# Last stage of a routed feed-forward kernel: upper halves loaded per chunk, two additions in a row, stores issued by ScalarE

**Profile.** How to read it: one execution, slowest core, us unless ns; L and a number is a source line. 1 busy time by engine, 2 the same in 40 slices (tenths; PEclk the granted TensorE clock), 3 DMA queues, 4 the chain that set the end, 5 groups by cost and what they waited for, 6 DMA issues and landing times.

```text
span 476.3 us, 14073 instructions
## 1 busy us (share of the span) xinstructions
PE 417.4 (88%) x4464; PEld 327.3 (69%) x4502; DVE 328.5 (69%) x1128; ACT 308.4 (65%) x890; POOL 259.5 (54%) x314
## 2 busy tenths in 40 slices
PE   2988799999999999999999998648999999999900
PEld 2554466666676666666666666547999999999900
DVE  3898365868788888788887987663655654554563
ACT  2677889889898888898888988362334334334300
POOL 5456842434368286584673844774556555555520
PEclk9999899999999999999999999777999999999975
DMA  4439300000000000000000000123333333232569
GB/s 132 129 90 276 121 1 3 2 2 1 3 20 30 1 31 18 13 30 6 24 24 6 31 14 32 54 86 90 93 106 93 93 100 102 76 92 74 154 178 294
DMA packets 43140, 32.43 MB, mean 68 GB/s; under 512 B 4465, under 2 KB 38770, under 8 KB 43106
## 3 DMA queue, kind: packets, MB, share of 16 engines
q1 hardware_dynamic: 38530, 22.30, 17.1%
q0 software_dynamic: 4576, 9.71, 5.9%
HBM read 18.50 MB, written 13.50 MB: 67 GB/s over the span
## 4 chain that ended last, share of the span: by engine, by line
PE 76%; DVE 8%; issue 4%; ACT 4%; DMA 3%; POOL 1%; SPq 1%; DVEq 0%; POOLq 0%; ACTq 0%
PE bank L1045 14%; PE bank L1172 13%; PE bank L1033 12%; PE bank L1023 12%; PE bank L1163 11%; PE bank L1019 5%; PE bank L1148 2%; ACT probs L536 2%; PE bank L1060 2%; DMA halves<-probs,ids 2%; PE bank L1053 2%; DVE rows_sb L645 1%; DMA KT<-halves 1%; SPq L323 1%; PE bank L1062 1%
## 5 line engine op out<-in xcount | busy, mean ns | idle before, releaser
L536 ACT ACTIVATE probs<-bank,nmax 128x128 f32<-128x128 f32 x512 | 143.8, 396 | 22.8 <-DVE nmax L683 22.8
L683 DVE TENSOR_REDUCE nmax<-bank 128x4 f32<-128x512 f32 x128 | 82.9, 686 | 37.7 <-PE bank L1023 34.8
L480 POOL DMA_INDIRECT halves<-probs,ids x75 | 72.6, 968 | 60.2 <-DVE probs L943 46.2
L617 ACT ACTIVATE rows_sb<-bank 128x384 f32<-128x384 f32 x100 | 49.1, 491 | 84.1 <-PE bank L1163 81.9
L415 POOL DMA_INDIRECT records<-record,places x64 | 63.3, 988 | 48.0 <-DVE places L807 32.0
L559 ACT COPY probsT<-bank 128x512 f32<-128x512 f32 x128 | 75.7, 619 | 7.7 <-PE bank L1033 6.1
L1172 PE MATMUL bank<-KT,rows_sb 128*128 128x128 f32 x600 | 71.1, 275 | 0.0
L1033 PE MATMUL bank<-ident,probs 128*128 128x128 f32 x512 | 71.0, 282 | 0.0
L1172 PEld LDWEIGHTS bank<-KT,rows_sb 128*128 128x128 f32 x600 | 69.0, 192 | 0.0
L1033 PEld LDWEIGHTS bank<-ident,probs 128*128 128x128 f32 x512 | 55.8, 142 | 17.9 <-issue 17.9
L1023 PE MATMUL bank<-Kx,Qx 32*128 32x512 f32 x384 | 61.8, 425 | 0.9
(11 more groups left out here) (164 smaller groups left out, 614.8 us busy)
## 6 DMA issues: line engine op xcount, KB each, us to landing
w_raw<-records SPq DMA_DIRECT2D x26, 207.0 KB
x_all<-in_x SPq DMA_DIRECT2D x8, 256.0 KB, 2.8
rows_sb<-in_ctx SPq DMA_DIRECT2D x8, 256.0 KB, 3.1
down_raw<-in_L_ffn_expert_down SPq DMA_DIRECT2D x1, 2048.0 KB, 15.8
QT<-halves SPq DMA_DIRECT2D x8, 256.0 KB, 5.7
KT<-halves SPq DMA_DIRECT2D x8, 256.0 KB, 5.1
out<-x_all SPq DMA_DIRECT2D x8, 256.0 KB, 4.3
records<-pad_rec SPq DMA_DIRECT2D x8, 207.0 KB, 2.9
```

Of the source, the lines that this page charges most:

```text
L480: nc.gpsimd.indirect_dma_start(halves[:, :], bass.IndirectOffsetOnAxis(ids[:, part:part + 1].bitcast(U32), 0), y[:, part, :], None).then_i ...
L536: e = nc.scalar.activation(probs[:, p, h], bank[g][:, (h - HG * g) * P:(h - HG * g + 1) * P], ACT.Exp, bias=nmax[:, p, h:h + 1])
L683: nc.vector.tensor_reduce(nmax[:, p, HG * g:HG * g + HG], bank[g][:].rearrange("p (h k) -> p h k", h=HG), AX.X, ALU.max, negate=True).then ...
```

**Old kernel.**

- median of 3 runs: 481.87 us (478.87 to 482.27)
- profiled execution, its own time: 479.37 us
- span of the profiled execution: 476.3 us
- busy: TensorE, VectorE, ScalarE, GpSimd: 88%, 69%, 65%, 54%
- granted TensorE clock, 450 to 455 us / 460 us to the end: 1.00 / 0.50 of full
- last stage: TensorE busy after 455 us: 0.00 us

**Task.**

```python
x = x + tanh(g_xattn) * attention(layernorm(x), ctx, ctx, Wq, bq, Wk, bk, Wv, bv, Wo, bo)   # 16 heads, causal
h = layernorm(x).reshape(4096, 128)
probs = softmax(h @ router_w + router_b)
top_w, top_idx = top_k(probs, 2)
comb = sum(top_w[..., None] * one_hot(top_idx, 8), axis=1)
output = 0
for e in range(8):
    output = output + comb[:, e:e+1] * (gelu(h @ expert_up[e].T) @ expert_down[e].T)
x = x + tanh(g_ffn) * output
```

**Modification.** The count of the last expert's records is kept after every chunk (8 further entries in `count`), and turned into a number of turns by the instructions that already did so for the 8 experts. SyncE loads a chunk's upper half when that many turns of the last expert have been scattered. VectorE adds lower and upper half of a chunk one after the other, then goes to the next chunk. The stores are issued on ScalarE's queue. VectorE has one more instruction, and one more wait, for each chunk that is routed.

```diff
-        count = sb("count", [1, NE])
+        count = sb("count", [1, NE + NC])
...
             for c in range(NC):
                 sp.dma_start(lows[:, CH * c:CH * c + CH], sums[0, :, CH * c:CH * c + CH]).then_inc(low_in[c], 16)
+            for c in range(NC):
+                t = sp.value_load(turns[0:1, NE + c:NE + c + 1], min_val=1, max_val=MOST_TURNS)
+                for part in range(PARTS):
+                    sp.wait_ge(added[part], (before_last + t) * 16 + ADDED0)
+                sp.dma_start(highs[:, CH * c:CH * c + CH], sums[1, :, CH * c:CH * c + CH]).then_inc(high_in[c], 16)
             for part in range(PARTS):
                 sp.wait_ge(added[part], done * 16 + ADDED0)
-            for c in range(NC):
-                sp.dma_start(highs[:, CH * c:CH * c + CH], sums[1, :, CH * c:CH * c + CH]).then_inc(high_in[c], 16)
-            for c in range(NC):
-                sp.wait_ge(final_ok, c + 1)
-                sp.dma_start(out[0:ROWS, :].rearrange("(b s) d -> s b d", s=P)[:, CH * c:CH * c + CH],
-                             x_all[:, CH * c:CH * c + CH, :]).then_inc(rows_in, 16)
...
+            for c in range(NC):
+                act.wait_ge(final_ok, c + 1)
+                act.dma_start(out[0:ROWS, :].rearrange("(b s) d -> s b d", s=P)[:, CH * c:CH * c + CH],
+                              x_all[:, CH * c:CH * c + CH, :]).then_inc(rows_in, 16)
...
-            def place_rows(turn):
+            def place_rows(turn, c):
                 chain.step(nc.vector.tensor_tensor(place[:], place[:], sel[:], ALU.mult))
+                dve.wait_ge(place_read, c + 2)
+                chain.step(nc.vector.tensor_scalar(count[:, bass.ds(c + NE, 1)], next_at[0:1, NE - 1:NE],
+                                                   float((NE - 1) * ROOM), None, ALU.subtract))
...
             for c in range(NC):
                 at = slice(CH * c, CH * c + CH)
                 dve.wait_ge(low_in[c], 16)
                 nc.vector.tensor_tensor(x_all[:, at], x_all[:, at], lows[:, at], ALU.add).then_inc(low_added, 1)
-            dve.wait_ge(low_added, NC)
-            for c in range(NC):
-                at = slice(CH * c, CH * c + CH)
+                dve.wait_ge(low_added, c + 1)
                 dve.wait_ge(high_in[c], 16)
                 nc.vector.tensor_tensor(x_all[:, at], x_all[:, at], highs[:, at], ALU.add).then_inc(final_ok, 1)
```

More of the change, by code:

```diff
@@ L60 @@
 CHUNK_STEPS = 8
-BODY_STEPS = 82
+BODY_STEPS = 84
 SENT0 = 16
@@ L195, in flamingo_block @@
         end_at = late_row[:, 0:0 + NE].bitcast(I32)
[L196 to L199, removed]
+        turns_i = late_row[:, NE:NE + NE + NC].bitcast(I32)
+        turns = late_row[:, NE + NE + NC:NE + NE + NC + NE + NC].bitcast(I32)
+        parts_i = late_row[:, NE + NE + NC + NE + NC:NE + NE + NC + NE + NC + NE + NC].bitcast(I32)
+        block_late = late_row[:, NE + NE + NC + NE + NC + NE + NC:NE + NE + NC + NE + NC + NE + NC + MOST_TURNS].bitcast(I32)
         blk = w_raw[:].rearrange("p a b -> p (a b)")[:, 0:PARTS * REC].rearrange("p (a c) -> p a c", a=PARTS)
@@ L833, in step @@
                 if places_due and j == 3:
-                    place_rows(1 - turn)
+                    place_rows(1 - turn, placed)
                 if routes and j == (3 if ends else 4):
@@ L874, in _ @@
             take_places(NC - 2)
-            place_rows(0)
+            place_rows(0, NC - 2)
             chain.step(nc.vector.tensor_scalar(block_late[:], block_ends[:], next_at[0:1, 0:1], None, ALU.is_gt))
@@ L889, in _ @@
             take_places(NC - 1)
-            place_rows(1)
+            place_rows(1, NC - 1)
             dve.wait_ge(place_read, NC + 1)
-            chain.step(nc.vector.tensor_tensor(count[:], next_at[0:1, :], room_at[0:1, :], ALU.subtract))
+            chain.step(nc.vector.tensor_tensor(count[:, 0:NE], next_at[0:1, :], room_at[0:1, :], ALU.subtract))
             chain.step(nc.vector.tensor_copy(end_at[:], next_at[0:1, :]))
```

**Forecast.** VectorE's additions were taken as the limit: 2.1 us from their earlier end and 1.2 us from the last store, against 0.3 us of added instructions, gave 3 us less, rounded a little up, for 478.3 us (474.5 to 482.0).

**Effect.** The edit saved 0.7% of the run time.

The changed kernel takes 476.75 us (median of 14 runs, 474.70 to 480.35), the kernel before 481.05 us (14 runs, 478.87 to 482.53). The ratio is 0.993 with a 95% interval from 0.991 to 0.9949: 3.4 us less (0.7%), or 2.5 to 4.3 us; the two medians lie 4.3 us apart, at the edge of that. The spans of the two profiled executions, 475.0 and 476.3 us, lie nearer together, because the changed one was already about 3 us behind where the change begins: the first `place_s`, which follows the first added instruction (0.14 us), starts at 138.0 us, in the kernel before at 135.2 us. So the last stage is compared by its tail, from the issue of the first lower load to the end of the span.

The account below looks back on a forecast made before the run.

Parts of the forecast that it names:

- the sum: Last stage: additions ending 2.1 us earlier and the last store 1.2 us less; with 0.3 us of added instructions, 3 us less.
- VectorE becomes the limit: Last stage: sixteen additions in a row, 10.5 us plus waits, set the end near 468.5 us, 2.1 us earlier.
- The last store, issued without others to queue behind: Behind the last addition: the last store is issued alone, taken at 1.2 us less.
- about six of eight: Behind the lower halves: upper loads covered by the last expert's earlier turns, if it has three, go out from 453.2 us.
- The added VectorE instruction per chunk: Each chunk: one more VectorE instruction of some 0.15 us, partly hidden, costing 0.3 us in all.
- The way to the other side: Last two turns: early loads delay both scatters, the last two loads start 6.5 us later, ending at 484 us; slower 0.06.

**Why the prediction was right in time and wrong on the limit.**

The main cause of the 3.4 us is the overlap: upper halves of chunks that the last expert's earlier turns cover are moved while the last turn is computed and scattered, in ten microseconds (8.4 to 18.4 us behind the first lower load) in which the kernel before moved 145 GB/s and the changed one 310 GB/s. With the upper loads alone put back behind the last scatter, and stores, additions and bookkeeping as changed, the ratio to the kernel before was 1.0015 (0.9983 to 1.0048): nothing of the gain was left. Whether the early loads would give it without the stores' move to ScalarE's queue was not tested; the stores' move without early loads gave a ratio of 1.000.

- Predicted was 478.3 us, 3 to 3.6 us less; measured 476.75 us at a ratio of 0.993, which is 3.4 us less. Time, direction and range held. That the two savings lie so close is in part luck: the profiles' last stage became 4.8 us shorter, where the sum had 3.3 us for it (2.1 and 1.2), and the timed kernel gained less than its last stage did.
- "VectorE becomes the limit" is the step that failed. Its sum looked right in the profile: sixteen additions and their waits took 460.07 to 472.22 us, 12.2 us, against 12.0 us predicted, and they ended 22.1 us behind the first lower load instead of 24.0 us, 1.9 us sooner against 2.1 us. The chain that ended last runs over VectorE's additions from 463.55 us on, too. But with the eight lower additions left out the kernel took 0.9923 of the time of before, no measurable gain on 0.993, as VectorE then waited for upper halves and ended 23.1 us behind the first lower load. With the additions in two passes they ended 19.8 us behind that load, and the tail (first lower load to the end of the span) was as long as ever, 25.2 against 24.9 us, as the stores then queued. So VectorE was the last link but not the limit alone: with less to do in it, or with its additions done earlier, loads and stores ended the kernel just as late.
- The last store, issued without others to queue behind, was taken at 1.2 us less. From the last addition's end to the end of the span 5.7 us became 2.8 us: the term was 2.9 us. It does not come from the early loads, as with the upper loads put back behind the last scatter, and the rest as changed, this stretch was just as short, 2.9 us. It comes with stores on ScalarE's queue whose additions are spaced out: with the stores moved and nothing else changed it was 3.9 us, and in the changed kernel with the additions in two passes 5.4 us. With lower and upper addition in a row, the last upper additions of two chunks start 1.33 us apart (470.20 and 471.53 us), while a store's 256 KB would take 0.8 us at 340 GB/s (an estimate), so the stores do not pile up. The last one is issued 0.03 us behind the last addition and lands in 2.3 us, against 0.7 us and 4.7 us before. But the term is no gain by itself. With it and without the early loads the additions ended 26.7 us behind the first lower load instead of 24.0 us, and the tail was as long as before (29.6 against 29.7 us). The early loads brought their end from 26.7 to 22.1 us: these 4.6 us are the gain in the profiles.
- The early loads were expected at once behind the lower ones, about six of eight. The first went out 6.4 us behind the first lower load, against 6.6 us predicted, although SyncE took 0.8 us from the last lower load's issue to it (455.71 to 456.52 us). From then on each took at least 1.2 us, as SyncE reads each chunk's number of turns and waits on three counters first, so only four were out when the last scatter started. Seven of the eight did not depend on that scatter: with the numbers of turns read ahead the seventh went out 4.3 us before it had landed. Reading them ahead gave no measurable time (0.9918 against 0.9923, both without the lower additions), since the eighth load then waits for the last scatter.
- The added VectorE instruction per chunk was put at some 0.15 us, partly hidden, 0.3 us in all. It took 0.13 to 0.14 us. Between the first and the last of the eight `place_s` (an instruction that follows the added one in each chunk) 177.2 us passed before and 177.3 us after, and from there to the tail's start 134.2 and 134.8 us: at most 0.7 us together, in single profiles.
- The way to the other side was that loads delay the scatters, for 484 us. The delay is real: the last scatter took 4.6 us beside the loads in the changed kernel, 5.23 us with the turns read ahead, and 2.24 us alone in the kernel before. It did not cost the gain, since only the eighth load waits for that scatter and the others run beside it. The Trainium skill, "DMA: Bandwidth & Descriptors", section "Queues, rings and completion order", says that a DMA engine takes turns between the queue rows that have work, packet by packet. These lengths agree with that; single packets were not looked at.

What stays open: which of the remaining limits (transfers, SyncE's order, the last scatter) sets the 24.9 us. The bytes come near it. Over their tails the kernel before and the changed one move the same amount:

```profile
446.60:476.30 29.70, 6.86 (x55) 6.63 (x54) 14.60 (x33) 1.96 (x4) 5.75 (x6) 0.68 0.83 235
450.08:475.00 24.92, 6.87 (x55) 6.65 (x54) 14.60 (x33) 1.97 (x4) 5.74 (x6) 0.70 0.97 280
```

That is 7.0 MB (24.92 us at 280 GB/s), which at the 341 GB/s of the busiest five microseconds would take 20.5 us, an estimate. With the upper loads cut to half of their bytes and no lower additions the tail was 24.2 us against 25.9 us with full loads, half of the 3.1 us that their bytes would take at 340 GB/s. Nor is it shown why the timed gain (2.5 to 4.3 us) is somewhat less than the 4.8 us of the two tails. The kernel with the upper loads put back, but with the added bookkeeping, took 0.7 us more than the kernel before at an equally long tail; if that is the bookkeeping's price, 4.1 us would be left, but the interval (0.8 us less to 2.3 us more) does not show it. The profiled execution of the changed kernel was 2.8 us late at 138 us, with only one of the added instructions done, and the time of either kernel varies by 4 to 6 us.

**What to carry to other kernels.**

Look for the stretch where the transfers lie idle behind the last piece of a dependency, and ask which of the later transfers depend on all of it and which only on an earlier part; here a count kept per chunk freed seven of eight loads from the last scatter, and four went out before it was even started. Moving the issue of transfers to another engine, alone, gained nothing measurable (1.000). And before a gapless engine is called the limit, see what feeds it and what it feeds: take some of its work out, and if the end stays, another limit lies just behind it. Divide a tail at the last instruction of the engine in question, too: with the upper loads put back, one part was 2.8 us shorter than in the kernel before and the other 2.7 us longer, which the sum of both does not show.

**What the hardware showed unexpectedly.**

Reading a number of turns into a register and waiting on it made a transfer costly to issue: in SyncE's loop at least 1.14 to 1.2 us passed from load to load, 0.8 to 1.1 us with the numbers read ahead and only the waits left, and 0.55 us where the eight loads follow each other (0.51 us and 0.04 us of issue, in the chain of the kernel with only the stores moved). And a 64 KB scatter of 128 rows, 2.24 us from issue to landing with no loads beside it, took between 3.3 us (with the upper loads put back behind the last scatter, at the first lower loads) and 6.1 us (with the turns read ahead, among the lower loads) where loads of 256 KB ran beside it.
